# Graph attention on one core: another order of the first turn's pieces, of the stacks and of one low part

### What does this kernel compute?

```python
def layer(x, adj, Wq, bq, Wk, bk, Wv, bv, Wf, bf):       # x: 32 x 256 x 384, adj: 32 x 256 x 256 bool
    q, k, v = heads(x @ Wq + bq), heads(x @ Wk + bk), heads(x @ Wv + bv)
    scores = einsum('bhqd,bhkd->bhqk', q, k) / sqrt(64)
    probs = softmax(scores + where(adj, 0.0, -9e15))
    ctx = merge_heads(einsum('bhqk,bhkd->bhqd', probs, v))
    return layernorm(x + ctx @ Wf + bf)                  # over the 384 features, eps 1e-5
```

### What does the change do?

In the first turn the work table alternates v pieces with q and k pieces of pair 1, and q of pair 2, chunk 0, moves into the second turn. q and k of pair 0's third chunk are made before the first scores, and v tiles 2 and 3 in the first unit instead. SyncE issues the third chunk's stack and the load of the last weight ahead of the residual's load, and in the first turn the next pair's first stack ahead of the load of x for pair 2. Pair 2's x is split later: on ScalarE after the last unit of the first turn, on VectorE after the second turn's first masking. From the third turn on (pair index above 1) VectorE takes the second place of unit 0 (q's low part) before it inverts the sums.

```diff
--- before.py
+++ after.py
@@ -94,16 +94,16 @@
         ([("o", -1, 1), ("o", -1, 2)], [("o", -1, 3)], []),
     ]
     WORK_FIRST = [
-        ([("q", 0, 2)], [("k", 0, 2)], []),
-        ([], [("q", 1, 0)], [("k", 1, 0)]),
+        ([("v", 0, 2)], [("v", 0, 3)], []),
+        ([("q", 1, 0)], [("k", 1, 0)], []),
+        ([("v", 1, 0)], [("v", 1, 1)], []),
         ([("q", 1, 1)], [("k", 1, 1)], []),
-        ([("q", 1, 2)], [("k", 1, 2)], [("v", 1, 0)]),
-        ([("v", 1, 1)], [("v", 1, 2)], [("v", 1, 3)]),
-        ([], [], [("q", 2, 0)]),
+        ([("v", 1, 2)], [("v", 1, 3)], []),
+        ([("q", 1, 2)], [("k", 1, 2)], []),
     ]
     WORK_SECOND = [
-        ([("c", -1, 0), ("c", -1, 1)], [("k", 1, 0)], [("c", -1, 2)]),
-        ([], [("o", -1, 0)], []),
+        ([("c", -1, 0), ("c", -1, 1)], [("q", 1, 0)], [("c", -1, 2)]),
+        ([("k", 1, 0)], [("o", -1, 0)], []),
         ([("q", 1, 1)], [("k", 1, 1)], [("v", 1, 0)]),
         ([("v", 1, 1), ("v", 1, 2)], [("v", 1, 3)], []),
         ([("q", 1, 2)], [("k", 1, 2)], []),
@@ -129,7 +129,7 @@
 
 
     FIRST = [("x", 0, 5), ("x", 1, 6), ("x", 2, 7), ("q", 0, 0), ("k", 0, 1), ("q", 1, 2), ("k", 1, 3), ("v", 0, 4),
-             ("v", 1, 0), ("v", 2, 1), ("v", 3, 7)]
+             ("v", 1, 0), ("q", 2, 1), ("k", 2, 7)]
     FIRST_X = FIRST[:C]
 
 
@@ -343,9 +343,7 @@
                 sp.dma_start(out_rows[j.n], y_of(j)).then_inc(out_stored[j.par], 16)
 
             def turn(i):
-                if i.n == 0:
-                    stack_heads(i, 2)
-                if i.n + 2 < PAIRS:
+                if 0 < i.n < PAIRS - 2:
                     load_x(i.plus(2))
                 elif i.n == PAIRS - 2:
                     load_resid(i.plus(1))
@@ -353,6 +351,8 @@
                     load_adj(i.plus(1))
                 if i.n + 1 < PAIRS:
                     stack_heads(i.plus(1), 0)
+                if i.n == 0:
+                    load_x(i.plus(2))
                 if i.n >= 2:
                     store(i.plus(-2))
                 if i.n + 1 < PAIRS:
@@ -374,10 +374,11 @@
 
             stack_heads(Pair(0), 0, (0,))
             stack_heads(Pair(0), 1)
-            load_resid(Pair(0))
+            stack_heads(Pair(0), 2)
 
             sp.wait_ge(w_ready[WK], 1)
             sp.dma_start(w_raw[WF], weights[WF]).then_inc(w_loaded[WF], 16)
+            load_resid(Pair(0))
             turns(turn)
             last = Pair(PAIRS - 1)
             store(last.plus(-1))
@@ -558,7 +559,7 @@
                             take(*piece)
                     if i.n == 0 and u == 0:
                         split_x(i.plus(1))
-                    if u == (5 if i.n else 4) and i.n + 2 < PAIRS:
+                    if u == 5 and i.n + 2 < PAIRS:
                         split_x(i.plus(2))
 
             act.dma_start(w_raw[WQ], weights[WQ]).then_inc(w_loaded[WQ], 16)
@@ -706,7 +707,12 @@
 
                 for u in range(UNITS):
                     mask_scores(i, u)
+                    if i.n == 1 and u == 0:
+                        split_x(i.plus(1))
                     take_all(u, 0)
+                    if u == 0 and i.n > 1:
+
+                        take_all(u, 1)
                     invert_sums(i, u)
                     if u == 4 and i.n == 0:
                         split_low(WF)
@@ -718,13 +724,14 @@
                         moments(i.plus(-1))
                     if u == 5 and i.n + 1 == PAIRS:
                         normalise(i.plus(-1))
-                    take_all(u, 1)
+                    if u or i.n < 2:
+                        take_all(u, 1)
                     take_all(u, 2)
                     if i.n == 0 and u == 0:
                         split_x(i.plus(1))
                     if u == 3 and i.n + 2 < PAIRS:
                         turn_x(i.plus(2))
-                    if u == (5 if i.n else 4) and i.n + 2 < PAIRS:
+                    if u == 5 and 0 < i.n < PAIRS - 2:
                         split_x(i.plus(2))
 
             split_high(WQ)
@@ -735,9 +742,11 @@
             nc.vector.tensor_copy(bias_cols[:], turned_bank[1][:, 0:3 * C]).then_inc(bias_cols_ready, 1)
             split_low(WK)
             dve.wait_ge(bias_cols_ready, 1)
-            for kind, n, bank in FIRST[C:]:
+            for kind, n, bank in FIRST[C:C + 4]:
                 take(kind, Pair(0), n, bank)
             turn_x(Pair(1))
+            for kind, n, bank in FIRST[C + 4:]:
+                take(kind, Pair(0), n, bank)
             turns(turn)
             last = Pair(PAIRS - 1)
             last_context_low(0)
```

### Where does the old version spend its time?

One profiled execution on the slowest core, in us unless ns is written; L12 is line 12 of the kernel. 1 busy time (PEld: TensorE's weight loads), 2 busy tenths in 40 slices (PEclk: granted clock), 3 DMA queues, 4 the chain that ended last, 5 costly groups with the idle time before them and its releaser, 6 DMA issues.

```text
span 701.9 us, 13048 instructions
## 1 busy us (share of the span) xinstructions
PE 681.4 (97%) x4353; PEld 596.7 (85%) x4353; DVE 425.0 (61%) x1363; ACT 446.2 (64%) x1221; POOL 289.5 (41%) x522
## 2 busy tenths in 40 slices
PE   8987999999999999999999999999999999999995
PEld 7877798997979889798988979899797988979884
DVE  3534645766557575656756566565666757565575
ACT  3545766766666757576666666666666666667662
POOL 2122534435344354444425244344444426244662
PEclk9998999999999999999999999999999999999998
DMA  9995977786879958697786869968687886859412
GB/s 237 242 209 114 175 183 144 174 186 127 215 126 223 186 146 195 114 235 143 188 192 118 212 124 223 185 151 192 114 226 143 197 191 116 211 125 235 113 48 90
DMA packets 89652, 118.76 MB, mean 169 GB/s; under 512 B 46953, under 2 KB 64754, under 8 KB 89586
## 3 DMA queue, kind: packets, MB, share of 16 engines
q1 hardware_dynamic: 89104, 116.55, 74.9%
q10 hardware_dynamic: 482, 1.38, 0.7%
HBM read 29.82 MB, written 12.58 MB: 60 GB/s over the span
## 4 chain that ended last, share of the span: by engine, by line
PE 76%; DVE 7%; ACT 7%; issue 3%; SPq 3%; DMA 2%; POOL 1%; ACTq 1%; POOLq 0%; DVEq 0%
PE proj_bank L760 33%; PE ctx_bank L760 15%; PE score_bank L778 11%; PE turned_bank L791 10%; ACT probs L481 4%; PE proj_bank L805 4%; DVE xt_low L698 3%; PE ctx_bank L805 2%; DMA qk_stack<-qk_flat 2%; DVE qk_flat L649 2%; ACT qk_flat L514 1%; ACT probs_t L490 1%; DVE y_sb L662 1%; SPq L337 1%; DVE probs L611 1%
## 5 line engine op out<-in xcount | busy, mean ns | idle before, releaser
L409 POOL TENSOR_SCALAR probs<-probs,inv_col 128x256 f32<-128x256 f32 x384 | 183.0, 495 | 382.3 <-DVE inv_col L619 382.3
L481 ACT ACTIVATE probs<-probs,low_col 128x256 f32<-128x256 f32 x384 | 191.6, 501 | 138.8 <-DVE low_col L611 138.6
L611 DVE CUSTOM_DVE_ANT_0 probs<-score_bank,mask 128x256 f32<-128x256 f32 x384 | 139.2, 418 | 20.8 <-PE score_bank L778 20.8
L778 PEld LDWEIGHTS score_bank<-qk_stack 128*128 128x128 f32 x768 | 102.7, 189 | 9.1 <-issue 6.3
L778 PE MATMUL score_bank<-qk_stack 128*128 128x256 f32 x768 | 108.9, 284 | 1.0 <-DMA qk_stack<-qk_flat 1.0
L490 ACT COPY probs_t<-turned_bank 128x512 f32<-128x512 f32 x192 | 101.5, 580 | 12.3 <-PE turned_bank L791 11.4
L791 PE MATMUL turned_bank<-ident,probs 128*128 128x128 f32 x768 | 102.0, 275 | 2.6 <-POOL probs L409 2.4
L649 DVE SCALAR_TENSOR_TENSOR qk_flat<-proj_bank,bias_cols,qk_flat 128x512 fp32r<-128x512 f32 x66 | 49.4, 749 | 83.5 <-ACT qk_flat L514 83.5
L791 PEld LDWEIGHTS turned_bank<-ident,probs 128*128 128x128 f32 x768 | 89.6, 142 | 11.8 <-POOL probs L409 4.5
L481 ACT ACTIVATION_READ_ACCUMULATOR probs<-probs,low_col 128x1 f32 x384 | 72.1, 188 | 0.0
L805 PE MATMUL proj_bank<-probs_t,v_sb 128*64 128x256 f32 x504 | 60.1, 383 | 2.1 <-DVE qk_flat L649 2.1
(11 more groups left out here) (116 smaller groups left out, 1209.6 us busy)
## 6 DMA issues: line engine op xcount, KB each, us to landing
qk_stack<-qk_flat SPq DMA_DIRECT2D x95, 384.0 KB, 4.2
qk_stack<-qk_flat SPq DMA_DIRECT2D x285, 128.0 KB, 4.0
x_raw<-in_x_dram SPq DMA_DIRECT2D x60, 192.0 KB, 4.9
y_sb<-in_x_dram SPq DMA_DIRECT2D x15, 768.0 KB, 5.2
out_dram<-y_sb SPq DMA_DIRECT2D x15, 768.0 KB, 3.6
adj_raw<-in_adj_dram SPq DMA_DIRECT2D x16, 128.0 KB, 5.7
xt<-in_x_dram SPq DMA_DIRECT2D x2, 384.0 KB, 5.3
x_raw<-in_x_dram SPq DMA_DIRECT2D x1, 768.0 KB, 5.3
```

What stands on the lines that cost most here:

```text
L409: nc.gpsimd.tensor_scalar(tile, tile, inv_col[:, at:at + 1], 1.0, ALU.mult, ALU.mult).then_inc(scaled, 1)
L481: nc.scalar.activation(tile, tile, ACT.Exp, bias=low_col[:, at:at + 1], scale=-1.0, accum_out=sum_col[:, at:at + 1]).then_inc(exp_done, 1)
L611: nc.vector.tensor_tensor_reduce(out=probs[:, u % 2, k], in0=score_bank[(2 * u + h) % 3][:, q * S:(q + 1) * S], in1=mask[:, i.par, (u % 2) ...
L778: mm = nc.tensor.matmul(banks[h][:, q * S:(q + 1) * S], qk_stack[:, c, h, 0, rows], qk_stack[:, c, h, part, keys], start=part == 1, stop=p ...
```

### How fast was the old version?

| what | value |
|---|---|
| time, median of 3 | 702.8 us (701.86 to 702.82) |
| profiled execution | 703.68 us |
| span of the profiled execution | 701.9 us |
| granted TensorE clock, mean | 0.989 of full speed |
| TensorE busy (matmul) | 681.4 us, 97% of the span |
| VectorE, ScalarE, GpSimd busy | 425.0, 446.2, 289.5 us |
| DMA | 118.76 MB, mean 169 GB/s |
| chain that ended last: TensorE's share | 76% |

### Faster or slower?

New time over old: 0.9977, so close to no change.

The changed kernel takes 701.28 us (median of 11 runs, 700.02 to 702.62) against 702.83 us (11 runs, 701.86 to 703.58). The ratio is 0.9977 with a 95% interval of 0.9968 to 0.9985: faster by 1.6 us, about half of the 3.0 us that were forecast, and inside the range of 694.5 to 703.5 us.

A forecast was written before the change was run, and what follows sets the result against it. The prediction took TensorE, busy 97% of the span, as the bound. From 702.8 us it took off the 12 us ceiling and added back 9 us of new losses: about 699.8 us, range 694.5 to 703.5.

The forecast's parts named there:

- What bounds the kernel: Whole kernel: TensorE is the bound, busy 97% of the span; gains where it idles or runs slowly reach the end undiminished.
- The ceiling of about 12 us: First turn: at most 5 us of slow clock, flat-tile waits of 2.0 and 3.7 us, 1.0 us before the first scores.
- Both waits for the flat tiles go: First turn: TensorE's waits of 2.0 and 3.7 us, flat tiles waiting for copies into the stacks, should both disappear.
- x lands between 53 and 56 us, VectorE stands from about 49 us: First turn: pair 2's x, loaded behind a stack, lands near 53 to 56 us; VectorE reaches it after unit 3, near 49.
- TensorE then stands some 5 us: First turn, unit 5 scores: VectorE, waiting for x, can't mask unit 4, so TensorE stands some 5 us.
- Two to three us of slow clock, two for the split x: First turn: 2 to 3 us of slow clock after TensorE's stand; pair 1's first q meets its split x about 2 us early.
- The low part ahead of the sums does nothing: VectorE taking q's low part before the sums gains nothing: the exponentials end before that q anyway, and slack covers it.

### Why the gain was half of the forecast

The main cause of the measured outcome: in the profiled executions the change removed 12.5 us of TensorE's waits and slow clock and brought 9.6 us of new ones, 8.3 of them (6.5 of wait, 1.8 of slow clock) because it moved the load of x for pair 2 behind a stack. VectorE then stood 6.9 us in program order for x, could not mask the next unit, and TensorE stood 6.5 us for the masks. With the load put back ahead of the stack alone the kernel took 693.34 us, and with x turned two units later and the transfers untouched 694.13 us, against 701.28 us: either way the 7 to 8 us come back.

That loss was forecast, and the terms give the forecast 3 us in the profiled executions (3.1). The half that is missing in the medians is not a term of the first turn's trace: the profiled execution of the kernel before lies 0.85 us above its median and that of the changed kernel 0.68 us below. The forecast took a loss that it had read in an execution of 703.68 us off a median of 702.8 us. Which waits are longer or shorter in the other executions no trace shows.

- **What bounds the kernel.** The forecast said that TensorE is the bound and that only its waits and slow clock in the first turn can pay. This held: the 3.2 us won by the second turn were still there at the end of the profiled execution (3.1 us). The Trainium skill, Perfetto Trace Analysis, section Identifying the Most-Contended Engine, warns that matmul busy time "is not a good measure of how close you are to roofline". The trace before agrees, for a cause of its own: the window from 60 to 70 us counts 10.00 us busy at 0.76 of the clock.
- **The ceiling of about 12 us.** Right for the terms it had: 6.9 us of waits and 4.9 of slow clock in the trace before. It left out 0.7 us that the q of pair 2 lost to its split x at the end of the first turn, and that the change removes.
- **Both waits for the flat tiles go.** Right; neither is in the trace after. One assumption in it was the order of pieces: with the pieces not alternated ScalarE stood 5.5 us for the stack again, so the early third chunk alone does not remove both.
- **x lands between 53 and 56 us, VectorE stands from about 49 us.** Right: 55.7 and 48.8 us. The way there differed. The first stack of pair 1 began 3.2 us earlier than before (38.20 against 41.40 us), not 2, and its eight copies were issued in 7.7 instead of 9.7 us, so x was issued from 45.9 us, some 3 us sooner than the forecast implied; its loads then took 5.6 to 7.3 us to land. The Trainium skill, DMA: Bandwidth & Descriptors, section Queues, rings and completion order, has each DMA engine take its descriptors in ring order. The trace agrees: the stack's last copy, issued at 45.19 us, landed after 6.3 us (near 51.5), the first load of x behind it, issued at 45.91, after 6.0 us (near 51.9) and the last at 55.7.
- **TensorE then stands some 5 us.** This step was mis-sized: 6.5 us in the profiled execution, 1.5 us more, because x came at the late end of the stretch given and 2.3 us of turning and the first masks had to follow it.
- **Two to three us of slow clock, two for the split x.** Both were set too high: 1.8 and 1.3 us. In the profiled execution this offset the two steps before that were too low, the 0.7 and the 1.5 us; that the sum of the terms came out as forecast there (12.5 - 9.6 against 12 - 9) is in part luck.
- **The low part ahead of the sums does nothing.** Right as far as these runs can tell: with it undone the kernel took 701.19 us, 0.1 us less.

### What carries over to other kernels?

When several transfers share one full queue, order them by when an engine that runs in program order comes to them, not by which one has just cost a wait: here a load issued 7 us later than before put a 6.9 us wait on VectorE that cost TensorE 6.5 us. An early consumer is the other handle: moving the instruction that waits, two units later, was worth nearly as much (7.2 us) as moving the transfer (7.9 us). When a change of several parts moves little, look for one part that eats what the others win. And when a forecast of 3 us rests on one profiled execution, see first how far that execution stands from the median: here 0.85 us before and 0.68 us after, half of what was forecast.

### What was not expected of the hardware?

Kernels whose TensorE waits hang on a landing of the full queue scatter more: 700.02 to 702.62 us for the changed kernel (11 runs), and 8 runs each of it with the sums inverted ahead of q's low part again (699.43 to 702.60) and with the q, k and v pieces not alternated (699.44 to 703.16). The first four runs of each of the three span 1.8 to 3.2 us, the four runs with x loaded ahead of the stack 0.8 us and the four with x turned later 0.6 us. Four runs are few, so this is an indication, but one profiled execution of such a kernel can stand 0.7 to 0.9 us from its median, as both did here.

The slow clock did not grow with the wait: after TensorE had stood 6.5 us, 1.8 us were lost at the lower level (granted 0.50 from 58 to 62 us, and 0.80 already from 52 to 58 us, while TensorE stood), while in the trace before a wait of 2.0 us was followed by 1.9 us and one of 3.7 us by 3.0 us.
